# A recommendation tower on one NeuronCore: three more embedding tables read by one-hot products, and first-layer products behind the interactions

## The chip, the cores and the metric

The kernel runs on one core of a Trainium2 chip. The metric is the device time of one execution in microseconds (us), the median of several runs. Engines are named as the profile names them: PE (TensorE matmul; PEld its weight loads), DVE (VectorE), ACT (ScalarE), POOL (GpSimd), SP (SyncE, which here only issues transfers).

## The reference

For 512 samples, 26 embedding rows of 128 numbers are looked up, one in each of 26 tables (5 of 1000 rows, 14 of 1250, 6 of 12,500, 1 of 125,000). With the dense features they make 27 vectors a sample; all 351 pairwise dot products, with the dense features before and behind them, go through three layers, all in fp32.

```python
e = jnp.stack([tbl_0[ids[:, 0]], ..., tbl_25[ids[:, 25]]], axis=1)
combined = jnp.concatenate([dense[:, None, :], e], axis=1)
z = jnp.einsum('bfd,bgd->bfg', combined, combined)[:, iu0, iu1]   # 351 pairs
h = jnp.concatenate([dense, z, dense], axis=1)
h = jnp.maximum(h @ W_top1 + b_top1, 0.0)     # 607 -> 512
h = jnp.maximum(h @ W_top2 + b_top2, 0.0)     # 512 -> 256
y = h @ W_top3                                # 256 -> 1
```

## The kernel before

There are four tiles of 128 samples. What the interactions need is `feat`: 128 numbers (partitions) by sample by slot, one slot for each of the 27 vectors ("classes").

**One-hot tables.** Eight small tables, and a ninth for samples 256 to 511 alone (`LATE`), are read by matmul. A table comes in 8 or 10 chunks of 128 rows. SP loads it and its row of ids; ACT rounds it to a high part (`split_hi`, L384), DVE makes the rest as a low part (`split_lo`, L489); DVE makes most chunks' one-hot matrices of 128 x 512 (`make_hot`, L499), ACT one to three a table (L396, L402). PE multiplies each chunk's matrix with both parts (`hot_products`, L262, L263: two products of 512 columns a chunk), into one of two PSUM banks in turn, and ACT copies the class to `feat` (`keep_class`, L408, L409). Before the products of table q, PE waits until ACT has counted q copies (`hot_feat_ready`), so that the bank is free.

**Gathered tables.** POOL gathers rows of the other tables with one indirect transfer for each class and tile (L231), 70 in all, into a buffer for two tiles (`rows`). PE transposes them in groups of up to four (`turn_rows`, L274) into two PSUM buffers in turn, and ACT copies each group to `feat` (`keep_rows`, L422). Tables `FIRST_FILL` and `FILL` say between which steps a group is transposed.

**A tile's steps.** `gram_products` (L287): for each sample one product of 32 by 32 slots, 128 a tile (two records each in the trace), all into one PSUM tensor; seven classes stand twice in `feat`, so that every pair lies in reach. DVE transposes the result in blocks (L531) and packs the 351 pairs with three copies (L546); PE transposes them (`turn_pairs`, L299); DVE copies them out (L553). Layer 1 has one product with the dense features (`layer1_dense`, L310; L317 for the last block) and three with pairs (`layer1_pairs`, L320) for each of four blocks of 128 outputs; ACT and DVE apply bias and relu by turns. Layer 2 has eight products (L335), layer 3 two (L343). The dense operand of layer 1 is slot 0 of `feat`, so its columns lie 34 numbers apart. All order is written out by hand, with counting semaphores.

Of the kernel before, what the change touches and what calls it, by code (L numbers as in the profile page):

```python
# [3 lines left out]

# [12 lines left out]
P = 128  # L17
# [6 lines left out]
SLOTS = 34  # L24
STAT0, STAT = 2, 32
MOVING = 32
REPEATED = SLOTS - FEATURES

# [3 lines left out]
ONE_HOT = [5, 8, 11, 18, 24, 0, 2, 3]  # L32
LATE, LATE_FROM = 4, BATCH // 2
HOT = ONE_HOT + [LATE]
GATHERED = [n for n in range(TABLES) if n not in HOT] + [LATE]
CHUNK = P
TABLE_RING = 4


CLASS_FEATURE = [0] + [1 + n for n in ONE_HOT + GATHERED]  # L40
GATHER0 = 1 + len(ONE_HOT)
LATE_CLASS = FEATURES - 1

GROUPS = [list(range(c, min(c + 4, FEATURES))) for c in range(GATHER0, FEATURES, 4)]


def gathered_of(t, g):

    return [c for c in GROUPS[g] if c != LATE_CLASS or t * P < LATE_FROM]

FILL = [([], [1, 2], [3, 4])] + [([0, 1], [2, 3], [4])] * (TILES - 3) + [([0, 1], [2], [3, 4]), ([], [], [])]

FIRST_FILL = [[], [0], [1], [2], [3], [], [4], []]

ACT_CHUNKS = [1, 1, 1, 1, 1, 1, 2, 3, 1]
ACT_RING = 4
HOT_RING = 9  # L60

RECTS = [(2, 27, 1, 5, False), (2, 19, 6, 8, False), (21, 8, 6, 8, True)]
# [5 lines left out]
def pair_rows():  # L71

    rows = []
    for c0, nc_, k0, nk, _ in RECTS:
        for c in range(c0, c0 + nc_):
            for k in range(k0, k0 + nk):
                i, j = sorted((CLASS_FEATURE[c % FEATURES], CLASS_FEATURE[(c + k) % FEATURES]))
                rows.append(DIM + i * FEATURES - i * (i + 1) // 2 + j - i - 1)
    return rows


def dlrm_tower_kernel(nc, dense, ids, hot_ids, tables, w_dense, w_pairs, b1, w2, b2, w3, out):
# [3 lines left out]
    with ExitStack() as ctx:  # L86
# [6 lines left out]
        def sem(name):  # L93
            return ctx.enter_context(nc.semaphore(name))

        chunks_of = [tables[n].shape[0] // CHUNK for n in HOT]
        most_chunks = max(chunks_of)
        counts = sorted(set(chunks_of))

        ids_sb = sb("ids_sb", [P, TILES, TABLES], i32)  # L100
        hot_ids_sb = sb("hot_ids_sb", [CHUNK, len(HOT), BATCH], i16)
        table = sb("table", [CHUNK, TABLE_RING, most_chunks, DIM])
        table_hi = sb("table_hi", [CHUNK, 3, most_chunks, DIM], f32r)
        table_lo = sb("table_lo", [CHUNK, 2, most_chunks, DIM], f32r)
# [7 lines left out]
        rows = sb("rows", [P, 2, len(GATHERED), DIM])  # L112
        feat = sb("feat", [DIM, BATCH, SLOTS])
        gram = sb("gram", [P, MOVING, STAT])
# [12 lines left out]
        y_sb = sb("y_sb", [1, BATCH])  # L127

        rows_ps = ps("rows_ps", [P, 2, 4, P])
        gram_ps = ps("gram_ps", [P, P // 4, STAT])  # L130
        pairs_ps = ps("pairs_ps", [P, 4, P])
        dense_ps = ps("dense_ps", [P, TILES, P])
        h2_ps = ps("h2_ps", [P, H2C, 4 * P])
        y_ps = h2_ps[0:1, 0, P:2 * P]

        h1_ps = [dense_ps[:, 0, :], gram_ps[:, 0:4, :].rearrange("p a b -> p (a b)"),
                 gram_ps[:, P // 8:P // 8 + 4, :].rearrange("p a b -> p (a b)"), pairs_ps[:, 0, :]]
        hot_ps = [h2_ps[:, 1, :], pairs_ps[:, :, :].rearrange("p a b -> p (a b)")]

        ids_in, dense_in, w1_in, w2_in = sem("ids_in"), sem("dense_in"), sem("w1_in"), sem("w2_in")  # L140
        hot_ids_in = [sem(f"hot_ids_in_{q}") for q in range(len(HOT))]
        table_in = [sem(f"table_in_{q}") for q in range(len(HOT))]
        first_table_rest_in = sem("first_table_rest_in")
        gathered = [[sem(f"gathered_{t}_{g}") for g in range(len(GROUPS))] for t in range(TILES)]
        ident_zero, ident_ready = sem("ident_zero"), sem("ident_ready")
        row_no_int_ready, row_no_ready = sem("row_no_int_ready"), sem("row_no_ready")
        hi_ready, lo_ready, hot_ready, hot_used = sem("hi_ready"), sem("lo_ready"), sem("hot_ready"), sem("hot_used")
        distance_ready, act_hot_ready = sem("distance_ready"), sem("act_hot_ready")
        dense_turned, hot_done, hot_feat_ready = sem("dense_turned"), sem("hot_done"), sem("hot_feat_ready")
        w1x_ready = sem("w1x_ready")  # L150
        rows_turned, feat_ready = sem("rows_turned"), sem("feat_ready")
        gram_done, gram_ready, packed = sem("gram_done"), sem("gram_ready"), sem("packed")
# [5 lines left out]
        NG = len(GROUPS)  # L158

        def chunks(q):  # L160
            return chunks_of[q]

        def samples(q):
            return slice(0 if q < len(ONE_HOT) else LATE_FROM, BATCH)

# [11 lines left out]


        used_dve = [chunks_before(q) + k + 1 for q in range(len(HOT)) for k in range(dve_chunks(q))]
        used_act = [chunks_before(q) + k + 1 for q in range(len(HOT)) for k in range(dve_chunks(q), chunks(q))]  # L180

        block = ctx.enter_context(nc.Block())

        @block.sync
        def _(sp):
            sp.dma_start(ids_sb[:, :, :], ids.rearrange("(t p) f -> p t f", p=P)).then_inc(ids_in, 16)

            def load_table(q, parts=1):

                rows_of = tables[HOT[q]].rearrange("(p k) d -> p k d", p=CHUNK)  # L190
                sp.dma_start(hot_ids_sb[:, q, :], hot_ids[q:q + 1, :].partition_broadcast(CHUNK)
                             ).then_inc(hot_ids_in[q], 16)
# [5 lines left out]
            load_table(0, parts=2)  # L198
            load_table(1)
            sp.dma_start(dense_sb[:, :, :], dense.rearrange("(t p) d -> p t d", p=P)).then_inc(dense_in, 16)  # L200
            for q in range(2, TABLE_RING):
                load_table(q)
            for q in range(TABLE_RING, len(HOT)):
                sp.wait_ge(lo_ready, q - TABLE_RING + 2)
                load_table(q)
# [11 lines left out]
        def _(pool):  # L217
# [7 lines left out]
            for t in range(TILES):  # L225
                for g in range(NG):
                    if t >= 2:
                        pool.wait_ge(rows_turned, (t - 2) * NG + g + 1)
                    for c in gathered_of(t, g):
                        f = CLASS_FEATURE[c]  # L230
                        nc.gpsimd.indirect_dma_start(  # L231
                            rows[:, t % 2, c - GATHER0, :], None, tables[f - 1],
# [4 lines left out]
        def _(pe):  # L237
            def turn_dense():
                pe.wait_ge(ident_ready, 1)
                pe.wait_ge(dense_in, 16)  # L240
                for t in range(TILES):
                    last = nc.tensor.transpose(dense_ps[:, t, :], dense_sb[:, t, :], ident[:, :])
                last.then_inc(dense_turned, 1)

            def hot_products(q):
                if q >= 2:
                    pe.wait_ge(hot_feat_ready, q)
                for k in range(chunks(q)):
# [4 lines left out]
                    if k < dve_chunks(q):  # L253
                        at = dve_chunks_before(q) + k
                        pe.wait_ge(hot_ready, at + 1)
                        moving = hot[:, at % HOT_RING, samples(q)]
                    else:
                        at = act_chunks_before(q) + k - dve_chunks(q)
                        pe.wait_ge(act_hot_ready, at + 1)
                        moving = act_hot[:, at % ACT_RING, samples(q)]  # L260
                    rows_t = hot_ps[q % 2][:, samples(q)]
                    nc.tensor.matmul(rows_t, table_hi[:, q % 3, k, :], moving, start=k == 0, stop=False)  # L262
                    nc.tensor.matmul(rows_t, table_lo[:, q % 2, k, :], moving,  # L263
                                     start=False, stop=k == chunks(q) - 1).then_inc(hot_used, 1)

            def turn_rows(t, groups):
                for g in groups:
                    n = t * NG + g
                    group = gathered_of(t, g)
                    pe.wait_ge(gathered[t][g], 16 * len(group))  # L270
                    if n >= 2:
                        pe.wait_ge(feat_ready, n - 1)
                    for s, c in enumerate(group):
                        last = nc.tensor.transpose(rows_ps[:, n % 2, s, :], rows[:, t % 2, c - GATHER0, :], ident[:, :])  # L274
                    last.then_inc(rows_turned, 1)

            def gram_products(t):
                pe.wait_ge(feat_ready, (t + 1) * NG)
                if t == 0:
                    pe.wait_ge(hot_feat_ready, 1 + len(ONE_HOT))  # L280
                if t >= 1:
                    pe.wait_ge(h1_even, 2 * t)
                    pe.wait_ge(h1_odd, 2 * t)
# [314 lines left out]
```

## Time and profile before

| what | value |
|---|---|
| median of 3 runs | 122.71 us (122.22 to 122.74) |
| the profiled execution | 123.01 us, span 120.6 us |
| busy: PE, PEld | 94.6 us (78%), 80.2 us (66%) |
| busy: DVE, ACT, POOL | 54.2 us (45%), 66.6 us (55%), 77.2 us (64%) |
| mean granted TensorE clock | 0.943 |

The span runs from the first to the last instruction of the program; 2.4 us of the profiled execution lie around it. Matmul ends are modelled, so a busy PE isn't PE at its peak; a sum of busy times says nothing on which engine is waited for.

### The profile page before, as it was taken

The numbers are of one execution on the slowest core, as the hardware profiler recorded it, in microseconds if no ns is written. First come the engines' busy times: TensorE is split into PE (matmuls) and PEld (weight loads), VectorE is DVE, ScalarE is ACT, GpSimd is POOL, SyncE is SP. The second block draws the span as 40 slices with busy tenths as digits, with TensorE's granted clock in tenths as the row PEclk, the third lists the DMA queues.
The fourth block names the chain that finished last, engine by engine and source line by source line (L and its number), as shares of the span: only waits on it lengthen the run. The fifth ranks groups of instructions, "written<-read, shape, count | busy, mean of one in ns | idle before, by whom it ended". The sixth has DMA issues, their size and how long they took to land.

```text
span 120.6 us, 3384 instructions
## 1 busy us (share of the span) xinstructions
PE 94.6 (78%) x1478; PEld 80.2 (66%) x1478; DVE 54.2 (45%) x116; ACT 66.6 (55%) x89; POOL 77.2 (64%) x77
## 2 busy tenths in 40 slices
PE   0049998986707999998699995989986499939992
PEld 0037877855506788886699984779765399837890
DVE  2179992968795579476232110612123102006311
ACT  4087699999999949989026530773107041401212
POOL 2778787877777778776777767777677773000000
PEclk9999999999995599999999999999999558999999
DMA  2799997275899621121211212212122221000000
GB/s 40 254 305 355 374 319 277 56 276 109 307 254 234 186 56 41 31 58 49 64 50 44 71 49 65 49 44 65 49 67 53 53 56 44 5 0 5 0 0 1
DMA packets 7644, 13.31 MB, mean 110 GB/s; under 512 B 2446, under 2 KB 4622, under 8 KB 7630
## 3 DMA queue, kind: packets, MB, share of 16 engines
q1 hardware_dynamic: 5390, 8.51, 22.8%
q0 software_dynamic: 2240, 4.59, 13.7%
q8 instruction: 11, 0.18, 0.6%
q14 instruction: 3, 0.02, 0.1%
HBM read 13.10 MB, written 0.00 MB: 109 GB/s over the span
## 4 chain that ended last, share of the span: by engine, by line
PE 39%; POOL 32%; issue 12%; DMA 11%; ACT 2%; DVE 2%; POOLq 1%
POOL rows L231 32%; DMA rows<-tbl,ids_sb 9%; PE gram_ps L287 5%; PE pairs_ps L262 5%; PE pairs_ps L263 5%; PE gram_ps L320 4%; PE rows_ps L274 4%; PE h_ps L262 3%; PE h_ps L263 3%; PE dense_ps L320 2%; DMA ids_sb<-ids 2%; PE pairs_ps L320 2%; PE gram_ps L310 2%; PE h_ps L335 1%; PE pairs_ps L317 1%
## 5 line engine op out<-in xcount | busy, mean ns | idle before, releaser
L231 POOL DMA_INDIRECT rows<-tbl,ids_sb x70 | 76.5, 1093 | 22.7 <-issue 20.7
L499 DVE TENSOR_SCALAR hot<-hot_ids_sb,row_no 128x512 fp32r<-128x512 int16 (+1 forms) x68 | 27.8, 473 | 6.1 <-DMA hot_ids_sb<-hot_ids 3.6
L422 ACT COPY feat<-rows_ps 128x512 f32<-128x512 f32 (+2 forms) x20 | 19.9, 1041 | 11.0 <-PE rows_ps L274 11.0
L262 PE MATMUL h_ps<-hot,table_hi 128*128 128x512 f32 (+1 forms) x38 | 15.2, 408 | 8.0 <-DVE table_lo L489 7.6
L274 PE MATMUL rows_ps<-ident,rows 128*128 128x128 f32 x70 | 11.6, 296 | 9.3 <-DMA rows<-tbl,ids_sb 9.3
L287 PE MATMUL gram_ps<-feat 128*32 128x32 f32 x1024 | 13.1, 199 | 5.8 <-issue 4.8
L274 PEld LDWEIGHTS rows_ps<-ident,rows 128*128 128x128 f32 x70 | 8.5, 149 | 12.0 <-DMA rows<-tbl,ids_sb 10.9
L287 PEld LDWEIGHTS gram_ps<-feat 128*32 128x32 f32 x1024 | 10.9, 109 | 8.2 <-issue 6.9
L489 DVE TENSOR_TENSOR table_lo<-table,table_hi 128x1024 fp32r<-128x1024 f32 (+2 forms) x10 | 12.2, 1225 | 9.0 <-ACT table_hi L384 8.5
L263 PE MATMUL h_ps<-hot,table_lo 128*128 128x512 f32 (+1 forms) x38 | 14.6, 393 | 0.0
L262 PEld LDWEIGHTS h_ps<-hot,table_hi 128*128 128x128 f32 x38 | 7.9, 209 | 9.6 <-DVE table_lo L489 7.6
L384 ACT CAST table_hi<-table 128x1024 fp32r<-128x1024 f32 (+2 forms) x10 | 10.4, 1038 | 6.3 <-DMA table<-tbl 6.3
L262 PE MATMUL pairs_ps<-hot,table_hi 128*128 128x512 f32 x30 | 13.6, 453 | 0.0
L263 PE MATMUL pairs_ps<-hot,table_lo 128*128 128x512 f32 x30 | 13.0, 432 | 0.0
L531 DVE STREAM_TRANSPOSE gram<-gram_ps 128x1024 f32<-128x1024 f32 x4 | 5.0, 1250 | 17.7 <-PE gram_ps L287 17.7
L396 ACT ACTIVATE distance<-hot_ids_sb,minus_row_no 128x512 f32<-128x512 int16 x12 | 8.8, 730 | 0.1
L263 PEld LDWEIGHTS h_ps<-hot,table_lo 128*128 128x128 f32 x38 | 7.9, 207 | 1.3
L335 PE MATMUL h_ps<-h,w_sb 128*128 128x128 f32 x64 | 8.1, 278 | 0.0
L409 ACT COPY feat<-h_ps 128x512 f32<-128x512 f32 (+1 forms) x5 | 5.6, 1112 | 4.5 <-PE h_ps L263 4.5
L402 ACT ACTIVATE act_hot<-distance 128x512 fp32r<-128x512 f32 x12 | 7.6, 631 | 0.4
L440 ACT COPY y_sb<-h_ps 1x128 f32<-1x128 f32 x4 | 1.0, 255 | 12.1 <-PE h_ps L343 12.1
L335 PEld LDWEIGHTS h_ps<-h,w_sb 128*128 128x128 f32 x64 | 7.5, 192 | 0.1
(52 smaller groups left out, 112.0 us busy)
## 6 DMA issues: line engine op xcount, KB each, us to landing
table<-tbl SPq DMA_DIRECT2D x4, 640.0 KB, 6.6
table<-tbl SPq DMA_DIRECT2D x4, 512.0 KB, 7.7
hot_ids_sb<-hot_ids SPq DMA_DIRECT2D x9, 128.0 KB, 4.9
rows<-tbl,ids_sb POOLq DMA_INDIRECT x70, 3.2
w1p<-w_pairs SPq DMA_DIRECT2D x1, 702.0 KB
table<-tbl SPq DMA_DIRECT2D x2, 256.0 KB, 4.4
w1d<-w_dense SPq DMA_DIRECT2D x1, 512.0 KB
w_sb<-w SPq DMA_DIRECT2D x1, 512.0 KB
```

The costliest lines, as they stand in the source:

```text
L231: nc.gpsimd.indirect_dma_start(rows[:, t % 2, c - GATHER0, :], None, tables[f - 1], bass.IndirectOffsetOnAxis(ap=ids_sb[:, t, f - 1:f], ax ...
L262: nc.tensor.matmul(rows_t, table_hi[:, q % 3, k, :], moving, start=k == 0, stop=False)
L263: nc.tensor.matmul(rows_t, table_lo[:, q % 2, k, :], moving, start=False, stop=k == chunks(q) - 1).then_inc(hot_used, 1)
L274: last = nc.tensor.transpose(rows_ps[:, n % 2, s, :], rows[:, t % 2, c - GATHER0, :], ident[:, :])
L287: last = nc.tensor.matmul(gram_ps[32 * j:32 * j + STAT, i, 0:MOVING], feat[:, b, STAT0:STAT0 + STAT], feat[:, b, 0:MOVING], start=True, st ...
L320: last = nc.tensor.matmul(h1_ps[m], w1p[:, n, m * P:(m + 1) * P], pairs_t[:, n, :], start=False, stop=n == PAIR_TILES - 1)
L335: last = nc.tensor.matmul(h2_ps[:, m, 0:P], w2_sb[:, k, m * P:(m + 1) * P], h1[:, k, :], start=k == 0, stop=k == H1C - 1)
L384: nc.scalar.copy(table_hi[:, q % 3, first:end, :], table[:, q % TABLE_RING, first:end, :]).then_inc(hi_ready, 1)
L396: nc.scalar.activation(distance[:, :], hot_ids_sb[:, q, :], ACT.Abs, bias=minus_row_no[:, counts.index(chunks(q)), k:k + 1]).then_inc(dist ...
L422: nc.scalar.copy(own[:, :, c0:c0 + k].rearrange("d b s -> d s b"), rows_ps[:, n % 2, 0:k, :]).then_inc(feat_ready, 1)
L489: nc.vector.tensor_tensor(table_lo[:, q % 2, first:end, :], table[:, q % TABLE_RING, first:end, :], table_hi[:, q % 3, first:end, :], ALU. ...
L499: nc.vector.tensor_scalar(hot[:, n % HOT_RING, samples(q)], hot_ids_sb[:, q, samples(q)], row_no[:, counts.index(chunks(q)), k:k + 1], Non ...
```

## The change

Eleven tables instead of nine are read whole by one-hot products (the half table is gone), and 15 instead of 17 or 18 classes a tile are gathered: 60 gathers instead of 70. `rows` holds all four tiles, so no gather waits for a transpose. No class stands twice in `feat` (28 slots; the 28th is set to zero): a gram product now takes 32 numbers from a sample's slot 0 on against 26 slots, DVE transposes its two halves side by side, and two copies pack the pairs. `dense_t` is a second, contiguous form of the dense features for layer 1. The id rows come in three transfers (1, 3 and 7 rows), the first from ACT's queue. Layers 1 and 2 of a tile follow the gram products of the next one.

```diff
-ONE_HOT = [5, 8, 11, 18, 24, 0, 2, 3]
-LATE, LATE_FROM = 4, BATCH // 2
-ACT_CHUNKS = [1, 1, 1, 1, 1, 1, 2, 3, 1]
+ONE_HOT = [5, 8, 11, 18, 24, 0, 2, 3, 4, 6, 7]
+GATHERED = [n for n in range(TABLES) if n not in ONE_HOT]
+ACT_CHUNKS = [1] * len(ONE_HOT)
+ID_BATCHES = [(0, 1), (1, 4), (4, len(ONE_HOT))]
+FIRST_FILL = [[], [], [], [], [], [(0, 0)], [(0, 1), (0, 2)], [(0, 3)], [(1, 0)], [(1, 1)], [(1, 2)]]
+FILL = [([(1, 3)], []), ([(2, 0), (2, 1), (2, 2)], [(2, 3)]), ([(3, 0), (3, 1), (3, 2)], [(3, 3)]), ([], [])]
...
-        rows = sb("rows", [P, 2, len(GATHERED), DIM])
+        dense_t = sb("dense_t", [DIM, BATCH])
+        rows = sb("rows", [P, TILES, len(GATHERED), DIM])
...
-                    if t >= 2:
-                        pool.wait_ge(rows_turned, (t - 2) * NG + g + 1)
...
+            gram_products(0)
+            turn_rows(FILL[0][0])
+            turn_pairs(0)
+            turn_rows(FILL[0][1])
+            for t in range(1, TILES):
                 gram_products(t)
...
+                for m in range(H1C):
+                    layer1(t - 1, m)
+                layer2(t - 1)
+                turn_rows(FILL[t][0])
                 turn_pairs(t)
+                layer3(t - 1)
+                turn_rows(FILL[t][1])
+            t = TILES - 1
+            for m in range(H1C):
+                layer1(t, m)
+            layer2(t)
+            layer3(t)
...
+            def keep_dense():
+                act.wait_ge(dense_turned, 1)
+                src = turn_ps[:, :, :].rearrange("d t b -> d (t b)")
+                nc.scalar.copy(dense_t[:, :], src).then_inc(dense_t_ready, 1)
+                nc.scalar.copy(feat[:, 0:BATCH, 0], src).then_inc(hot_feat_ready, 1)
+
+            def keep_class(q):
+                act.wait_ge(hot_used, chunks_before(q + 1))
+                nc.scalar.copy(feat[:, 0:BATCH, 1 + q], hot_ps[q % 2]).then_inc(hot_feat_ready, 1)
...
+                if q == 1:
+                    keep_dense()
+                keep_class(q)
+                keep_rows(FIRST_FILL[q])
```

On ACT, from the third table's high part on (`h_ps`, `left_ps` are banks of table products; `dense_ps`, `turn_ps` hold the transposed dense features), this stood before:

```order
L384 CAST table_hi<-table 128x1024
L408 COPY feat<-dense_ps 128x512
L409 COPY feat<-dense_ps 128x512
L408 COPY feat<-h_ps 128x512
L409 COPY feat<-h_ps 128x512
L396 ACTIVATE distance<-hot_ids_sb,minus_row_no 128x512
L402 ACTIVATE act_hot<-distance 128x512
L384 CAST table_hi<-table 128x1024
```

And now:

```order
L358 CAST table_hi<-table 128x1024
L386 COPY feat<-left_ps 128x512
L369 ACTIVATE distance<-hot_ids_sb,minus_row_no 128x512
L375 ACTIVATE act_hot<-distance 128x512
L358 CAST table_hi<-table 128x1024
L381 COPY dense_t<-turn_ps 128x512
L382 COPY feat<-turn_ps 128x512
L386 COPY feat<-right_ps 128x512
L369 ACTIVATE distance<-hot_ids_sb,minus_row_no 128x512
```

The dense features' copies stood before the fourth table's high part (the L384 row behind the one-hot pair) and now stand behind it; the copy of each class is one instead of two.

On PE, ahead of the third tile's gram products, from the third tile's second pair of row groups on, before:

```order
L274 MATMUL rows_ps<-ident,rows 128x128 x8
L320 MATMUL dense_ps<-pairs_t,w1p 128x128 x3
L320 MATMUL gram_ps<-pairs_t,w1p 128x128 x6
L317 MATMUL pairs_ps<-feat,w1x 128x128
L320 MATMUL pairs_ps<-pairs_t,w1p 128x128 x3
L274 MATMUL rows_ps<-ident,rows 128x128
L335 MATMUL h_ps<-h,w_sb 128x128 x8
L287 MATMUL gram_ps<-feat 32x32 x128
```

And now, from the last block of the first tile's layer 1 on (L272 gram, L297 and L302 layer 1, L315 layer 2, L259 transposes of gathered rows, L282 of pairs, L322 layer 3):

```order
L297 MATMUL right_ps<-dense_t,w1x 128x128
L302 MATMUL right_ps<-pairs_t,w1p 128x128 x3
L315 MATMUL out_ps<-h,w_sb 128x128 x4
L315 MATMUL left_ps<-h,w_sb 128x128 x4
L259 MATMUL rows_ps<-ident,rows 128x128 x12
L282 MATMUL turn_ps<-ident,pairs 117x128 x3
L322 MATMUL out_ps<-h,w_sb 1x128 x2
L259 MATMUL rows_ps<-ident,rows 128x128 x3
L272 MATMUL gram_ps<-feat 32x26 x128
```

Before, layers 1 and 2 of the second tile stood between the row transposes and the third run of gram products; now layers 1 and 2 of the first tile come first, and behind them, up to the gram products, stand transposes (15 of rows, 12 of these in one run) and the two products of layer 3.

## Rows read from the trace of the kernel before

**Rows 1.** The page, part 2: PEclk is the granted TensorE clock, in tenths.

```profile
PEclk9999999999995599999999999999999558999999
```

**Rows 2.** The page, part 4: shares of the chain that ended last.

```profile
PE 39%; POOL 32%; issue 12%; DMA 11%; ACT 2%; DVE 2%; POOLq 1%
```

**Rows 3.** The chain in order of time: start us, us, what.

```profile
27.82 0.30 issue
28.12 8.66 DMA rows<-tbl,ids_sb
...
44.71 0.23 PE h_ps L262
...
49.01 0.23 PE h_ps L263
...
62.46 0.97 PE gram_ps L310 x4
...
63.76 0.87 PE rows_ps L274 x8
64.64 0.71 PE dense_ps L320 x6
...
93.46 2.51 DMA rows<-tbl,ids_sb
...
115.85 1.80 PE h_ps L335 x16
```

**Rows 4.** Stretches: us, busy us (and instructions) by engine, PEclk, DMA share, GB/s.

```profile
core 0: us, PE busy (x) PEld busy (x) DVE busy (x) ACT busy (x) POOL busy (x), PEclk, DMA share, GB/s
...
13.60:18.40 4.80, 4.40 (x23) 3.44 (x21) 4.70 (x10) 4.80 (x6) 4.19 (x3) 1.00 0.95 328
...
89.50:93.70 4.20, 3.06 (x21) 2.39 (x18) 1.89 (x4) 2.50 (x3) 3.07 (x4) 1.00 0.21 52
93.70:100.50 6.80, 5.06 (x25) 4.75 (x24) 0.91 (x2) 1.49 (x2) 5.28 (x6) 0.50 0.22 58
...
103.90:108.40 4.50, 2.56 (x257) 2.40 (x257) 0.00 (x0) 0.00 (x0) 0.00 (x0) 1.00 0.01 4
```

**Rows 5.** The timeline: start us, us, engine, what, idle before it.

```profile
13.22 1.05 ACT L384 CAST table_hi<-table 128x1024 fp32r<-128x1024 f32 x1 [1.89 <-DMA table<-tbl]
...
14.17 1.19 ACT L408 COPY feat<-dense_ps 128x512 f32<-128x512 f32 x1
...
18.07 0.81 ACT L396 ACTIVATE distance<-hot_ids_sb,minus_row_no 128x512 f32<-128x512 int16 x1
...
18.45 0.50 PE L262 MATMUL h_ps<-hot,table_hi 128*128 128x512 f32 x1 [0.45 <-ACT feat L409]
...
19.45 1.03 ACT L384 CAST table_hi<-table 128x1024 fp32r<-128x1024 f32 x1
...
31.02 1.49 DVE L489 TENSOR_TENSOR table_lo<-table,table_hi 128x1280 fp32r<-128x1280 f32 x1 [1.34 <-ACT table_hi L384]
...
32.44 3.65 DVE L499 TENSOR_SCALAR hot<-hot_ids_sb,row_no 128x512 fp32r<-128x512 int16 x9
...
64.24 2.09 ACT L422 COPY feat<-rows_ps 128x512 f32<-128x512 f32 x2 [1.59 <-PE rows_ps L274]
...
70.22 3.18 PE L287 MATMUL gram_ps<-feat 128*32 128x32 f32 x216
...
85.29 1.93 PE L287 MATMUL gram_ps<-feat 128*32 128x32 f32 x139
...
89.82 0.66 PE L274 MATMUL rows_ps<-ident,rows 128*128 128x128 f32 x4
...
90.52 1.12 ACT L422 COPY feat<-rows_ps 128x512 f32<-128x512 f32 x1 [0.33 <-PE rows_ps L274]
...
108.44 1.25 DVE L531 STREAM_TRANSPOSE gram<-gram_ps 128x1024 f32<-128x1024 f32 x1 [6.07 <-PE gram_ps L287]
```

**Rows 6.** The tile of gathered rows: gathers, ns min/median/max.

```profile
L231 POOL DMA_INDIRECT rows<-tbl,ids_sb x70: 940/945/2026, 3.1 to 99.7; - x70
```

More of the change, by code:

```diff
@@ L73, in pair_rows @@
     rows = []
[L74 to L77, printed above, removed]
+    for first, step, cols in RECTS:
+        for r in range(HALF):
+            for k in range(cols):
+                at = first + step * r + k - PITCH * r
+                pair = (r, at - FEATURES) if at >= FEATURES else (HALF + r, at)
+                i, j = sorted(CLASS_FEATURE[c] for c in pair)
                 rows.append(DIM + i * FEATURES - i * (i + 1) // 2 + j - i - 1)
@@ L241, in turn_dense @@
                 for t in range(TILES):
-                    last = nc.tensor.transpose(dense_ps[:, t, :], dense_sb[:, t, :], ident[:, :])
+                    last = nc.tensor.transpose(turn_ps[:, t, :], dense_sb[:, t, :], ident[:, :])
                 last.then_inc(dense_turned, 1)
@@ L301, in turn_pairs, with layer1 @@
                 last.then_inc(pairs_turned, 1)
-            def layer1_dense(t):
-                if t == 0:
+            def layer1(t, m):
+                if t == 0 and m == 0:
                     pe.wait_ge(w1_in, 48)
                     pe.wait_ge(w1x_ready, 1)
-                    pe.wait_ge(hot_feat_ready, 1)
-                pe.wait_ge(gram_ready, t + 1)
-                for m in range(H1C - 1):
-                    nc.tensor.matmul(h1_ps[m], w1x[:, m * P:(m + 1) * P], feat[:, t * P:(t + 1) * P, 0],
-                                     start=True, stop=False)
@@ L313, in layer1_pairs @@
-            def layer1_pairs(t):
-                pe.wait_ge(pairs_ready, t + 1)
-                for m in range(H1C):
-                    if m == H1C - 1:
-                        nc.tensor.matmul(h1_ps[m], w1x[:, m * P:(m + 1) * P], feat[:, t * P:(t + 1) * P, 0],
-                                         start=True, stop=False)
-                    for n in range(PAIR_TILES):
-                        last = nc.tensor.matmul(h1_ps[m], w1p[:, n, m * P:(m + 1) * P], pairs_t[:, n, :],
-                                                start=False, stop=n == PAIR_TILES - 1)
-                    last.then_inc(h1_done, 1)
@@ L324, in layer2 @@
-            def layer2(t, first=0, end=H1C):
+                    pe.wait_ge(dense_t_ready, 1)
+                if t >= 1 and m == 0:
+                    pe.wait_ge(h2_odd, t)
+                if t >= 1 and m == 1:
+                    pe.wait_ge(h1_odd, 2 * t)
+                if m >= 2:
+                    pe.wait_ge(h1_odd if m % 2 else h1_even, 2 * t + 1)
+                nc.tensor.matmul(h1_ps[m], w1x[:, m * P:(m + 1) * P], dense_t[:, t * P:(t + 1) * P],
+                                 start=True, stop=False)
@@ L325, in layer2 @@
+                if m == 0:
+                    pe.wait_ge(pairs_ready, t + 1)
+                for n in range(PAIR_TILES):
+                    last = nc.tensor.matmul(h1_ps[m], w1p[:, n, m * P:(m + 1) * P], pairs_t[:, n, :],
+                                            start=False, stop=n == PAIR_TILES - 1)
+                last.then_inc(h1_done, 1)
+            def layer2(t):
                 if t == 0:
                     pe.wait_ge(w2_in, 48)
-                    pe.wait_ge(hot_feat_ready, 3 + len(ONE_HOT))
@@ L328, in layer2 @@
-                if t >= 1 and first == 0:
-                    pe.wait_ge(h2_even, t)
-                    pe.wait_ge(h2_odd, t)
+                else:
                     pe.wait_ge(y_ready, t)
-                for k in range(first, end):
-                    pe.wait_ge(h1_odd if k % 2 else h1_even, 2 * t + k // 2 + 1)
-                    for m in range(H2C):
-                        last = nc.tensor.matmul(h2_ps[:, m, 0:P], w2_sb[:, k, m * P:(m + 1) * P], h1[:, k, :],
+                for m in range(H2C):
+                    for k in range(H1C):
+                        if m == 0:
+                            pe.wait_ge(h1_odd if k % 2 else h1_even, 2 * t + k // 2 + 1)
+                        last = nc.tensor.matmul(h2_ps[m], w2_sb[:, k, m * P:(m + 1) * P], h1[:, k, :],
@@ L440, in keep_y @@
                 nc.scalar.copy(y_sb[0:1, t * P:(t + 1) * P], y_ps).then_inc(y_ready, 1)
+            load_hot_ids(act, 0)
             split_hi(0, 0, 2)
@@ L521, in _ @@
             make_hot(0, 4, dve_chunks(0))
-            for q in range(1, len(HOT)):
-                if q == len(HOT) - 1:
+            for q in range(1, NQ):
+                if q == NQ - 1:
                     dve.wait_ge(w1_in, 48)
```

331 lines of the change are left out of this document (145 added, 186 removed).

## The prediction

> **What bounds the kernel now.** Read first the shares of the chain that ended last [rows 2]: POOL holds 32% and the landing of transfers 11%, PE 39%. So the gathers are the largest chain that isn't arithmetic. The chain in order of time shows where they bind. The landing of a gather issued at 28.12 stands in it with 8.66 us, that of one issued at 93.46 with 2.51, and at the end of both PE had nothing else to do [rows 3]. Elsewhere PE has other work. Then read the granted clock [rows 1]: it falls to half twice, and both times behind such a wait for rows; around 36 to 42 us, and from 93.7 to 100.5, a stretch with a clock of 0.50 [rows 4], 1.2 instead of 2.4 GHz. What the reader is to see: before, PE loses time to gathers, and then again to the clock; but its own products nearly fill the rest, with PE busy 3.06 to 4.40 us in stretches of 4.2 to 4.8 [rows 4]. If the gathers go away, PE's own order is next.
>
> **What the change removes.** Ten of 70 gathers go, and no gather waits for a buffer. A gather takes 0.945 us at the median [rows 6]; with 0.30 us of issue between two gathers [rows 3] that is 1.25. While DVE works nearly all the time, from 13.6 to 18.4, three gathers take 4.8 us, 1.6 each [rows 4]. Now DVE is busy up to about 60 us: 57 us / 1.6 = 35 gathers by then, the other 25 at 1.25 are issued by 91, and land 2.5 us later [rows 3], at 94. Below I find that PE wants the last group at about 97.5. So the gathers should leave the chain, with 3.5 us to spare.
>
> The Trainium skill ("SBUF — State Buffer", section "Who interferes with whom") says that a DVE instruction in a two-port mode and a GpSimd one lock each other out for the whole instruction, and that gathers from the POOL queue starve for it; this speaks against a change that keeps DVE busy for longer. The trace agrees that gathers slow down beside DVE (1.6 against 1.25), not that they stop: with DVE busy 4.70 of 4.80 us, three still went out.
>
> **What it adds: the table stage, step by step.** PE's first two tables stay as they are. Their end hangs on the table loads, and I leave it. The third table is different. PE waits for two counted copies before it; before, these were dense and first class, and PE started at 18.45 after waiting 0.45 us [rows 5]. Now the second count is the dense copy, and on ACT this stands behind the fourth table's high part. From rows 5: third table's high part at 13.22, what follows a high part starts 0.95 later (13.22 to 14.17), and I take this for a copy too; a one-hot pair takes 1.4 (18.07 to 19.45); a copy to `feat` is done 1.25 after its start. High part, class copy, pair, high part, dense_t, dense copy: 13.2 + 0.95 + 0.95 + 1.4 + 0.95 + 0.95 + 1.25 = 19.7. The fourth table also lies behind 11 id rows of 128 KB instead of four; 0.9 MB more at 328 GB/s [rows 4] is 2.7 us, of which some is hidden, since ACT didn't wait for this table before (19.45, no idle). So PE starts its third table between 19.7 and 21; I take 20.3. Before, PE was done with the second table and four transposes at 18.0 (18.45 less 0.45); now the dense transposes stand in place of these four, and no others, so it is done at some 17.7 and stands idle for 2.6 us.
>
> From there on PE: three tables of 16 products at 0.23, 11.1 us; six of 20 products, each 4.53 (44.71 to 49.01 and the last product's 0.23), 27.2 us; 23 row transposes of 0.11 (0.87 for eight), 2.5 us [rows 3]. That ends at 61.1. DVE needs 1.49 + 3.65 = 5.1 us for a table of ten chunks [rows 5] against PE's 4.53 + 0.44: over six tables it loses 1 us of its lead, and it may be nine matrices, 3.65 us, ahead. I take it to stay ahead; if it doesn't, the stage ends up to 1 us later. The last class copy (1.2, and 0.2 around it) ends the stage: gram products start at 62.5, which was 54.6 before. The half table that ran behind the first gram, 2.6 us, is in it.
>
> **The tiles.** One run of gram products takes 4.5 us, of which PE is busy 2.56 [rows 4]; the rest is PE without instructions to run, which 26 columns instead of 32 don't mend. Bounds are 3.6 to 5.2; I take 4.5. First tile: to 67.0, then DVE's two half transposes (416 of 1024 elements, 0.51 each by the 1.25 of one [rows 5]), two copies of 351 elements together, 0.43 at the same rate, and 0.35 between the steps, 1.8 in all; the pair transposes 0.4: second gram at 69.3. This is 8.8 us earlier in the tile than before, since layers 1 and 2 come later.
>
> From one gram run to the next, counted from the end of the gram G. Layer 1 is 16 products of 0.235 (0.71 for three), 3.75. The dense products take this too and not the 0.48 of the strided form (0.97 for two) [rows 3]; that gives back 1 us a tile, but only where PE is what one waits for. Layer 2, eight products, 1.85 [rows 3] with 0.05: G + 5.6. DVE's pack of 1.8 lies beside it. Only now PE transposes the next rows, and ACT copies them: the first copy begins 0.70 after the transposes (89.82 to 90.52), and copies follow at 1.05 (2.09 for two) [rows 5]. Three copies end at G + 9.5, the short copy of y and the fourth, of three rows, at 10.6; PE, which has little left to do, waits. So the next gram starts at G + 10.7, a period of 15.2. Before, the same 15.1 passed from the second gram to the third (70.22 to 85.29 [rows 5]), with 17 rows and the strided products in it. So the tiles don't get shorter. Third gram 84.5, fourth 99.7, end 104.2.
>
> **The tail.** Behind the fourth gram stand layers 1 and 2 of the third tile, which were done before: 5.6 us, to 109.8. Pair transposes 0.35; layer 3 of the third tile waits for DVE's relu, to 110.9; layer 1, 3.75; layer 2, 1.85: 116.5. From the end of layer 2 (115.85 + 1.80 = 117.65) the span ran 2.95 us to 120.6 [rows 3]: 119.5. Before, the fourth gram started at 103.9 [rows 4]; the 4.2 us that it gains here are eaten by 3 us more of tail.
>
> **The clock.** Between the end of layer 2 and the next gram, 5 us, PE has only transposes and two small products. Before, the clock fell at 93.7, after a stretch of 4.2 us in which PE was busy 3.06 with eight transposes and three dense products [rows 4]. I expect a fall in one or two of these gaps. Unknown cost: nothing if the wait for ACT hides it; at most 2.5 us, half of the 5.06 that PE did at half clock last time [rows 4]. Gram runs half idle anyway, so I take 1.2 us.
>
> The Trainium skill ("TensorE: Matmul & The Clock Gate", section "Part 4: PE-mode transpose") holds that transposes don't count as work for the clock gate. By that every gap here would count as idle, and the clock would fall in both: 2.4 us instead of 1.2, a span of 121.9, which still lies in the forecast's own range. No row here separates transposes from the products beside them.
>
> **The sum.** 20.3 + 11.1 + 27.2 + 2.5 + 1.4 = 62.5; + 6.8 = 69.3; + 2 x 15.2 = 99.7; + 4.5 + 5.6 + 0.35 + 0.75 + 3.75 + 1.85 + 2.95 = 119.5; + 1.2 = 120.7. Around the span lie 2.4 us: 123.1, against 123.0 of the profiled execution; this lay 0.3 above the median, so 122.8 against 122.7.
>
> **Rivals.**
> - *No pause, shorter gaps (faster).* If PE starts its third table near 18.5 as before, DVE sets the pace and the stage ends about 1.5 us earlier; if copies to 28 slots take 0.85 instead of 1.05, each gap loses 0.8; if the clock holds, 1.2. Together 120.7 - 1.5 - 1.6 - 1.2 = 116.4, in time 118.5. For it speaks that ACT waited 1.89 us for the third table [rows 5], so that smaller transfers ahead may help; against it, that nothing shortens a copy. It decides when the third table starts before 19.3.
> - *The pause costs the clock (slower).* PE idle for 2.6 us or more may be enough to lose the clock, as the wait for the rows that landed at 36.8 did [rows 1, 3]. Then some 12 to 16 products take twice their 0.23 [rows 3], 2.8 to 3.7 us more, on the chain but for what DVE's pace hides; with 2.9 of it 123.6, in time 125.7 against the median. Against it: the fall before 36.8 stands behind a landing of 8.66 us, a much longer wait. It decides when the pause is over 3.5 us.
> - *The gathers still bind: the change doesn't do what it says.* If a gather beside DVE takes 2.0 us instead of 1.6 (the longest took 2.03 without issue [rows 6]), only 28 are out at 60, and the last lands at 102.5; fourth gram at 104.2, end at 125.2 with the clock's share, in time 127.3. Against it speaks the 1.6 of the busiest stretch [rows 4]. It decides above 1.8 us a gather. By the rule of the Trainium skill named above ("SBUF — State Buffer", "Who interferes with whom"), with full blocking, it would go this way and further.
>
> **Chances.** Forecast 45%, no pause 26%, clock in the pause 17%, gathers 12%. A run of three tells a change from none at about 0.5%, 0.6 us. The forecast's own range is 121.4 to 124.4; of its 45, 8 lie faster, 20 within 0.5%, 17 slower, since its unknown costs lie above more than below. Faster 8 + 26 = 0.34, same 0.20, slower 17 + 17 + 12 = 0.46. The range reaches from between the faster rival and the forecast, 119.3, to between the two slower ones, 126.4, and leaves out 2 in 10.
>
> **What would show it.** Right: POOL's last gather issued by 92 and no PE wait for rows; PE idle before the third table's products, released by ACT's dense copy; gram starts 15 us apart with PE waiting for ACT's copies; PEclk half in a slice near a gap. Wrong: PE waiting for `hot` matrices from DVE all through the table stage, gram runs under 3.6 us, or a last gram that starts before 97 or waits for a gather.

## The result, and the profile after

The changed kernel takes 125.97 us (median; 125.17 to 127.59) against 122.72 (122.22 to 124.53) on the same chip: ratio 1.0283, interval 1.0228 to 1.0339. It is slower by 2.8%. Ratios here and below compare the faster executions of each kernel; the profiles of e3, e4 and e9 (marked * below) are of executions over 1.5% above the fastest of their kernel, and only durations and waits are read from them. The profiled execution of the changed kernel took 125.17, with a span of 123.4.

From its page, the span, the granted clock by slices and the chain's shares by engine:

```profile
span 123.4 us, 3445 instructions
PEclk9999999999999999999997555599999999999999
PE 79%; issue 8%; ACT 5%; DMA 4%; DVE 2%; SPq 0%
```

Against [rows 1, 2]: POOL is gone from the chain, and no landing of rows stands in it. PE is now 79% of it. The clock falls once, not twice, but for twice as long, from 66.37 to 80.02: 13.65 us. Before, each of the two falls lasted 6.83 us (columns as in [rows 4]):

```profile
35.68:42.51 6.83, 5.68 (x16) 4.62 (x17) 4.20 (x8) 6.73 (x9) 5.53 (x5) 0.50 0.86 201
93.70:100.53 6.83, 5.09 (x25) 4.78 (x24) 0.91 (x2) 1.49 (x2) 5.31 (x6) 0.50 0.22 58
```

So both kernels spend as long at half clock, and that time doesn't set them apart. The busy time by stages of the changed kernel shows where its fall is (gram run, wait for the pack, gram run, layers 1 and 2 of the tile before, rows, and so on):

```profile
61.41:66.95 5.54, 3.84 (x257) 3.13 (x258) 0.00 (x0) 0.86 (x1) 4.06 (x5) 0.95 0.20 50
66.95:69.85 2.90, 1.76 (x7) 1.12 (x6) 1.81 (x4) 0.86 (x1) 2.29 (x3) 0.50 0.24 68
69.85:76.92 7.07, 4.59 (x258) 4.26 (x257) 0.56 (x1) 0.00 (x0) 5.24 (x7) 0.50 0.20 51
76.92:84.02 7.10, 7.10 (x51) 7.10 (x51) 2.51 (x6) 1.10 (x3) 5.41 (x6) 0.78 0.22 58
84.02:88.62 4.60, 2.83 (x23) 1.98 (x21) 0.91 (x2) 3.94 (x5) 3.55 (x4) 1.00 0.21 57
88.62:93.43 4.81, 3.69 (x257) 3.04 (x257) 0.00 (x0) 0.00 (x0) 3.59 (x5) 1.00 0.23 58
93.43:99.02 5.59, 5.59 (x50) 5.59 (x51) 2.42 (x6) 1.10 (x3) 3.26 (x4) 1.00 0.20 53
99.02:103.63 4.61, 2.84 (x24) 1.99 (x21) 0.91 (x2) 3.94 (x5) 0.00 (x0) 1.00 0.00 0
103.63:108.62 4.99, 2.56 (x257) 2.42 (x257) 0.00 (x0) 0.00 (x0) 0.00 (x0) 1.00 0.02 3
```

The second gram run takes 7.07 us at a clock of 0.50 (1.2 GHz), the third 4.81 at 1.00 (2.4 GHz); the layers of the first tile take 7.10 at 0.78, those of the second 5.59 at 1.00. The last gram run begins at 103.63, against 103.9 before [rows 4]. So what the changed kernel is slower by lies behind that point, where layers 1 and 2 of the third tile now stand: 19.7 us to the end instead of 16.7. PE on its timeline, at the third table and at the last gap (answering to [rows 5]):

```profile
16.74 0.60 PE L229 MATMUL turn_ps<-ident,dense_sb 128*128 128x128 f32 x4
19.02 0.50 PE L248 MATMUL left_ps<-hot,table_hi 128*128 128x512 f32 x1 [1.68 <-ACT feat L382]
...
102.14 0.55 PE L259 MATMUL rows_ps<-ident,rows 128*128 128x128 f32 x3
103.63 0.55 PE L272 MATMUL gram_ps<-feat 128*32 128x26 f32 x42 [0.94 <-ACT feat L393]
```

PE waits for ACT's dense copy before the third table, and for ACT's last row copy before a gram run, as foretold; for gathers it waits nowhere. POOL's gathers in the first 60 us, and on its timeline the longest (answering to [rows 6]):

```profile
L218 POOL DMA_INDIRECT rows<-tbl,ids_sb x30 | 46.5, 1549 | 12.2 <-issue 8.8 <-DMA ids_sb<-ids 3.3
...
14.45 3.60 POOL L218 DMA_INDIRECT rows<-tbl,ids_sb  x1 [0.30 <-issue]
```

Thirty gathers are out by 60 us; before it was 38 in the same time:

```profile
L231 POOL DMA_INDIRECT rows<-tbl,ids_sb x38 | 46.3, 1217 | 12.9 <-issue 11.3 <-DMA ids_sb<-ids 1.7
```

### The profile page after: what moved, and what is told of

It reads as the page before. It is cut to its first block, busy times and chain, and to the rows that moved or that the text cites. A ratio compares the mean times of both kernels' runs of the same rounds, so it can differ in the third digit from the quotient of the medians.

```text
span 123.4 us, 3445 instructions
## 1 busy us (share of the span) xinstructions
PE 99.3 (80%) x1508; PEld 84.5 (68%) x1508; DVE 65.3 (53%) x141; ACT 60.9 (49%) x80; POOL 75.6 (61%) x67
## 4 chain that ended last, share of the span: by engine, by line
PE 79%; issue 8%; ACT 5%; DMA 4%; DVE 2%; SPq 0%
PE gram_ps L272 12%; PE left_ps L248 11%; PE left_ps L249 11%; PE right_ps L248 9%; PE right_ps L249 8%; PE rows_ps L259 5%; PE left_ps L302 5%; PE right_ps L302 5%; DMA table<-tbl 4%; ACT feat L393 3%; PE out_ps L315 3%; PE left_ps L315 3%; PE left_ps L297 2%; PE right_ps L297 2%; PE out_ps L322 2%
## 5 line engine op out<-in xcount | busy, mean ns | idle before, releaser
L458 DVE TENSOR_SCALAR hot<-hot_ids_sb,row_no 128x512 fp32r<-128x512 int16 x89 | 36.6, 477 | 2.4 <-DMA hot_ids_sb<-hot_ids 2.4
L248 PE MATMUL left_ps<-hot,table_hi 128*128 128x512 f32 x48 | 20.6, 429 | 8.9 <-DVE table_lo L448 7.2
L272 PE MATMUL gram_ps<-feat 128*32 128x26 f32 x1024 | 14.7, 205 | 10.4 <-issue 7.9
L272 PEld LDWEIGHTS gram_ps<-feat 128*32 128x32 f32 x1024 | 12.6, 120 | 13.0 <-issue 10.3
L393 ACT COPY feat<-rows_ps 128x512 f32<-128x512 f32 (+1 forms) x16 | 16.9, 1119 | 7.7 <-PE rows_ps L259 7.4
L249 PE MATMUL left_ps<-hot,table_lo 128*128 128x512 f32 x48 | 20.0, 417 | 0.0
L248 PEld LDWEIGHTS left_ps<-hot,table_hi 128*128 128x128 f32 x48 | 9.8, 205 | 11.2 <-DVE table_lo L448 7.2
L448 DVE TENSOR_TENSOR table_lo<-table,table_hi 128x1280 fp32r<-128x1280 f32 (+2 forms) x12 | 15.1, 1260 | 2.0 <-ACT table_hi L358 1.0
L248 PE MATMUL right_ps<-hot,table_hi 128*128 128x512 f32 x41 | 16.2, 394 | 0.0
L249 PE MATMUL right_ps<-hot,table_lo 128*128 128x512 f32 x41 | 16.0, 390 | 0.0
L358 ACT CAST table_hi<-table 128x1280 fp32r<-128x1280 f32 (+2 forms) x12 | 12.9, 1077 | 4.2 <-DMA table<-tbl 4.1
L259 PE MATMUL rows_ps<-ident,rows 128*128 128x128 f32 x60 | 9.2, 283 | 1.7 <-ACT feat L393 1.7
L259 PEld LDWEIGHTS rows_ps<-ident,rows 128*128 128x128 f32 x60 | 7.1, 144 | 3.4 <-issue 2.5
```

What stands on the lines that cost most here:

```text
L248: nc.tensor.matmul(hot_ps[q % 2], table_hi[:, q % HI_RING, k, :], moving, start=k == 0, stop=False)
L249: nc.tensor.matmul(hot_ps[q % 2], table_lo[:, q % LO_RING, k, :], moving, start=False, stop=k == chunks(q) - 1).then_inc(hot_used, 1)
L272: last = nc.tensor.matmul(gram_ps[32 * j:32 * j + STAT, i, 0:MOVING], flat_feat[:, b * SLOTS:b * SLOTS + STAT], feat[:, b, 0:MOVING], star ...
L358: nc.scalar.copy(table_hi[:, q % HI_RING, first:end, :], table[:, q % TABLE_RING, first:end, :]).then_inc(hi_ready, 1)
L393: nc.scalar.copy(feat[:, t * P:(t + 1) * P, c0:c0 + k].rearrange("d b s -> d s b"), rows_ps[:, n % 2, 0:k, :]).then_inc(feat_ready, 1)
L448: nc.vector.tensor_tensor(table_lo[:, q % LO_RING, first:end, :], table[:, q % TABLE_RING, first:end, :], table_hi[:, q % HI_RING, first:e ...
```

## The experiments

All but e11 start from the changed kernel. The columns: time and ratio to the kernel before on the same chip; starts of the first and last gram run, span, end of the last gather and mean clock of the profiled execution.

| | us | ratio, interval | first | last | span | gathers | clock |
|---|---|---|---|---|---|---|---|
| after | 125.97 | 1.0283, 1.0228–1.0339 | 61.4 | 103.6 | 123.4 | 97.6 | 0.945 |
| e1 | 127.78 | 1.0397, 1.0233–1.056 | 61.6 | 103.9 | 124.9 | 100.6 | 0.932 |
| e2 | 128.45 | 1.0378, 1.015–1.0606 | 64.4 | 105.6 | 126.5 | 102.5 | 0.973 |
| e3* | 129.05 | none | 64.1 | 106.2 | 128.0 | 103.1 | 0.920 |
| e4* | 128.0 | none | 62.7 | 107.4 | 128.4 | 100.4 | 0.907 |
| e5 | 126.01 | 1.0296, 1.016–1.0432 | 61.6 | 104.2 | 123.4 | 64.1 | 0.945 |
| e6 | 126.42 | 1.0308, 1.0153–1.0464 | 59.6 | 101.5 | 122.4 | 97.9 | 0.944 |
| e7 | 128.48 | 1.0475, 1.0361–1.0588 | 60.1 | 107.2 | 126.6 | 104.0 | 0.973 |
| e8 | 127.39 | 1.0346, 1.0198–1.0495 | 61.0 | 105.3 | 126.1 | 87.4 | 0.919 |
| e9* | 131.3 | 1.0518, 1.0376–1.0661 | 60.2 | 111.4 | 130.0 | 104.1 | 0.908 |
| e10 | 130.95 | 1.0596, 1.0475–1.0716 | 60.0 | 108.8 | 128.2 | 102.0 | 0.947 |
| e11 | 116.82 | 0.953, 0.9464–0.9595 | 51.5 | 97.6 | 115.1 | 69.9 | 0.970 |
| e12 | 110.32 | 0.9027, 0.8975–0.9078 | 47.0 | 88.0 | 107.6 | 62.5 | 0.984 |

**What gathers cost: e5, e11, e12.** Theory: the gathers have left the chain, and tables and clock took what that gave. Rival: they still bind.

```diff
-for c in GROUPS[g]:                       # POOL
+for c in GROUPS[g][::2]:
-rows[:, t, c - GATHER0, :], ident[:, :])  # PE
+rows[:, t, c - s % 2 - GATHER0, :], ident[:, :])
```

> Edit: of each group of four gathered rows (three in the last) only the first and third are fetched, and each is transposed twice: 32 gathers instead of 60, everything else as in the changed kernel; the output is then not the reference's. If gathers beside DVE are what is near the chain (the changed kernel's 60th was issued at 97.6, in other kernels of the same order at up to 103.1, and wanted at 102.1), PE never waits for rows, the runs lie closer together, and the fast ones lie 0.5 to 2 us below the changed kernel's 126, near 124.5: the clock's share stays. If the gathers have left the chain, nothing moves by more than 0.5 us. If gathers were all that is wrong, the time falls to 121 or less.

> Edit on the kernel before: of each group only the first and third row are fetched, and each is transposed twice; the output is then not the reference's. If gathers held the kernel before, as its chain says (POOL 32%, two waits for rows of 4.2 and 1.7 us with a fall of the clock behind each), it becomes 6 to 10 us faster, near 114. If other work, DVE's pack or PE's own products, was as late at those places, it gains under 3 us.

```diff
-ONE_HOT = [5, 8, 11, 18, 24, 0, 2, 3, 4, 6, 7]
+ONE_HOT = [5, 8, 11, 18, 24, 0, 2, 3]     # with five groups a tile in FIRST_FILL and FILL
```

> Edit: e5 (of each group only the first and third row are fetched, 36 gathers here) with eight one-hot tables instead of eleven, so that the three last tables of 5.25 us each leave PE and DVE, and five row groups a tile instead of four; the order of the changed kernel stays. It stands against the kernel before with half its gathers (116.8), which has eight tables and a half. If the three tables are what the change pays with, 15.7 us go, two groups more come into the table stage (1.2) and one copy more into each gap (1.1 each), and the time is 110 to 114: the changed order by itself is then worth 3 us or more. If the order is what costs (gram runs behind each other, layers in the tail, the clock), the time is 116 or more.

The chain's shares by engine of e5, e11 and e12:

```profile
PE 78%; issue 9%; ACT 5%; DMA 3%; DVE 2%; SPq 0%
```

```profile
PE 43%; ACT 27%; issue 16%; DMA 7%; SPq 3%; DVE 1%; ACTq 0%
```

```profile
PE 75%; ACT 9%; issue 9%; DMA 4%; DVE 1%; SPq 0%
```

With half the gathers the changed kernel keeps its time (1.0296 against 1.0283): at its pace they bind no more. The kernel before gains 4.7%, 5.8 us, and PE no longer waits for rows in it, so all that could be won there by fewer gathers was 5.8 (I had expected 6 to 10). Between these two stands e12, within the 110 to 114 foretold: the new order with eight tables is 6.5 us better than e11. What the order alone gives stays open, since e11 has half a table more (2.6 us at the prediction's price) and 6.8 instead of 3.4 us at half clock. Three tables more, e5 against e12, cost 15.7. The steps -5.8, -6.5 and +15.7 make +3.4, against 3.25 measured; as each is the difference to the next kernel, their sum says only that e5 and the changed kernel take the same time, and it is the single steps that show what gathers and tables are worth. The chips differ, so each holds to about 1 us; some 2.5 of the 15.7 is the clock, which fell for 3.4 us in e12 and for 13.65 in e5 (an estimate: some 4 for the long fall, as found below, less the 1.6 that a fall of 3.4 cost in e2).

**What slows a gather: e8.** On DVE:

```diff
-nc.vector.tensor_scalar(hot[:, n % HOT_RING, :], hot_ids_sb[:, q, :],
+cols = BATCH if n < HOT_RING else P
+nc.vector.tensor_scalar(hot[:, n % HOT_RING, 0:cols], hot_ids_sb[:, q, 0:cols],
```

> Edit: as e1, and from the tenth on DVE writes only the first 128 of the 512 columns of each one-hot matrix, so that its instructions are as many but far shorter; the output is then not the reference's. If DVE's work is what makes gathers slow in the table stage (30 and 28 issued by 60 us, single ones of 3 to 5 us), over 38 are issued by 60 us, none takes over 2.5 us, and the last is issued before 90. If something else holds them up (the table transfers, the ids), 26 to 31 are issued by 60 us as now. PE's own pace stays; the first gram run starts near 60.

Other than this text says, the kernel that ran doesn't hold e1's edit; it stands against the changed kernel alone. Its gathers in the first 60 us:

```profile
L218 POOL DMA_INDIRECT rows<-tbl,ids_sb x38 | 44.1, 1160 | 14.4 <-issue 11.3 <-DMA ids_sb<-ids 3.2
```

As many DVE instructions, but shorter: 38 gathers instead of 30, at 1.16 us instead of 1.55, none over 2.22, and the last issued at 86.5. So DVE's work is what slows them. The time didn't fall, which agrees with e5; the clock fell three times here.

**The clock: e2, e4.** Theory: a clock fall in the first gram run costs 4 us.

```diff
+keep_busy(4)                              # products of 512 columns into out_ps
 gram_products(0)                          # +keep_busy(1) in each quarter
 turn_rows(FILL[0][0])
+keep_busy(5)
```

> Edit: 13 products of 512 columns, whose results nobody reads, on PE: four ahead of the first gram run, one in each quarter of it, five while DVE packs. If the clock fell at 66.37 since PE does little in and behind the first gram run, it now holds: the second gram run takes about 4.9 us instead of 7.0, the layers of the first tile 5.6 instead of 7.1, and the time falls by 2.5 to 3.5 us to 122.5 to 123.5, with some 1.2 us paid for the products in the gram run. If the fall hangs on the stall in the gram run alone, or costs nothing on the chain, the clock falls anyway, or the time stays within 1 us of the changed kernel or rises by the price of the products.

Busy time by stages of e2: first gram run, second, layers of the first tile, layers of the second:

```profile
64.44:70.53 6.09, 5.20 (x262) 3.84 (x262) 0.00 (x0) 0.32 (x1) 4.57 (x6) 1.00 0.23 57
73.06:78.14 5.08, 3.47 (x258) 2.91 (x257) 0.56 (x1) 0.00 (x0) 3.86 (x5) 1.00 0.21 55
78.14:83.74 5.60, 5.60 (x51) 5.60 (x51) 2.51 (x6) 1.10 (x3) 4.38 (x5) 1.00 0.23 61
...
93.77:100.99 7.22, 7.22 (x50) 7.22 (x51) 2.51 (x6) 1.10 (x3) 5.41 (x6) 0.76 0.21 56
```

The stages came out as expected: the clock holds, the second gram run takes 5.08 (7.07 after), the layers 5.60 (7.10). From second to third gram run it is 15.3 us instead of 18.8. The time missed, at 128.45: PE waited twice for rows in the table stage (1.34 and 1.27 us), so that the first gram run began 3.0 later, and the clock fell later, from 93.84 and from 110.9, at 1.6 us of layers each. So the price of the fall is shown by stages and not in the time, and keeping PE busy in one place didn't hold the clock elsewhere.

```diff
-gram_ps[32 * j:32 * j + STAT, i, 0:MOVING], ..., feat[:, b, 0:MOVING],
+gram_ps[32 * j:32 * j + STAT, i, :], ..., flat_feat[:, b * SLOTS:b * SLOTS + STAT],
```

> Edit: the gram products move 32 columns again, as before the change, instead of 26; nothing reads the six more. If a gram run is set by the supply of instructions, it keeps its length (4.8 to 5.6 at full clock) and the time stays within 0.5 us unless the clock changes; if by the columns, each run is longer by up to 0.6 us and the time by 2 us. If the narrower products are what lost the clock in the first gram run, it holds with 32 columns and the time falls by 3 us or more.

With 32 columns the last gram run takes 4.66 at full clock (4.99 after): columns don't set its length. The clock fell at 67.9 all the same, and in e11, with 32 columns, at 72.2, in a gram run too. The narrower products aren't what lost it.

**PE's order: e1, e6, e3, e7.**

```diff
-pe.wait_ge(hot_feat_ready, q)
+pe.wait_ge(hot_feat_ready, 1 if q == 2 else q)
```

> Edit: the third table's products wait for the first class copy alone (count 1) and no more for the dense copy. If PE sets the pace of the table stage, the 1.7 us that it stands idle before 19.02 go, the first gram run starts near 59.8 instead of 61.41, and the time is 1.3 to 1.7 us below that of the changed kernel (near 124.5), as long as the clock falls as it did. If DVE's matrices set the pace, PE waits for `hot` or `table_lo` later, the first gram run starts after 61.0, and the time falls by under 0.4 us.

PE's timeline of e1 at the end of the table stage:

```profile
58.18 0.39 PE L249 MATMUL left_ps<-act_hot,table_lo 128*128 128x512 f32 x1
61.04 0.66 PE L259 MATMUL rows_ps<-ident,rows 128*128 128x128 f32 x4 [2.47 <-DMA rows<-tbl,ids_sb]
```

Neither: the third table starts at 17.24, PE keeps the 1.6 us to the last table's last product (58.18, after 59.80), and then waits 2.47 us for the 27th gather, which ended at 59.4 here and at 54.8 in the changed kernel. So the gathers lie right behind the chain. The time shows no gain (1.0397).

e6 puts each row group of the table stage one table later, with e1's edit:

> Edit: as e1 (the third table waits for the first class copy alone), and the row groups of the table stage each stand one table later, so that the group which PE waited for in e1 is transposed behind the first gram run. If PE's order and the gathers together set the stage's end, PE now runs from 17.3 without a wait, the first gram run starts at 59.5 to 60.0 instead of 61.41, and the time is 1.2 to 1.8 us below the changed kernel's, if the last gathers, wanted 1.5 us earlier, don't take it back at the fourth gram run (then under 0.5 us). If DVE sets the stage's pace, the first gram run starts after 61.

The first gram run starts at 59.61, as foretold, now with DVE's matrices in the chain:

```profile
PE 48%; DVE 33%; issue 9%; ACT 5%; DMA 4%; SPq 0%
```

The span is 1.0 shorter than that of the changed kernel; the ratio doesn't tell them apart.

```diff
 for m in range(H1C):
+    if m % 2 == 0:
+        turn_rows(FILL[t][0][m // 2:m // 2 + 1])
     layer1(t - 1, m)
+turn_rows(FILL[t][0][2:])
 layer2(t - 1)
-turn_rows(FILL[t][0])
```

> Edit: the next tile's row groups are transposed between the first-layer products and copied between the relus, instead of all behind the second layer; the work is the same. If ACT's copies behind the second layer set the gap between gram runs, the period from the third to the fourth gram run falls from 15.0 to about 13, that from the second to the third by as much, and the time by 3.5 to 4.5 us, unless PE then waits for the last gathered rows (transposed at 102.1 and landed near 99 in the changed kernel), which would leave 2 to 3 us. If PE's own products fill the gap, or relus come late behind the copies and hold the layers up, the periods stay within 0.5 us and the time within 1 us.

> Edit: e6 and e3 together (rows of the next tile transposed and copied among the first layer's products). If the order were all that matters, the fourth gram run would start 5.5 us earlier, near 98, and the time would be near 120.5. If the gathers bind, as the 60th is issued at 97.6 at best and 103 in other runs, lands 2.5 later and needs a transpose and a copy of 1.7 together, the fourth gram run starts between 102 and 107 behind a wait for rows, and the time stays within 1 us of e6's.

Both run into the gathers. The chain's shares by engine of e7 (POOL has 61% in e3), and in it the landing that releases the last row group:

```profile
POOL 63%; issue 16%; PE 12%; DMA 5%; POOLq 1%; ACT 1%; DVE 0%
```

```profile
103.05 2.59 DMA rows<-tbl,ids_sb
```

These two orders of PE bring nothing: they only meet the gathers sooner. e3's time stays inconclusive (125.54 to 130.41).

**The tail: e9, e10.** On e6's order the third tile's layers go ahead of the last gram run, on PE, ACT and DVE:

```diff
+for m in range(H1C):
+    layer1(TILES - 2, m)                  # with rows (3, 2) in the middle
+layer2(TILES - 2)
+layer3(TILES - 2)
+turn_rows([(3, 3)])
 gram_products(TILES - 1)
```

> Edit: e6, and the third tile's three layers stand ahead of the last gram run again, as before the change, with two row groups of the last tile between them. If the 5.6 us of layers behind the last gram run are pure tail, the end comes 13.5 to 15 us after the last gram run begins instead of 19.8. That run can't begin before the last gathered rows are landed, transposed and copied (60th gather issued at 98 to 104 in these kernels, plus 4.2), so it begins at 102 to 108, and the time is 119 to 124.5, against 126 of the changed kernel and 122.7 of the kernel before. If the layers only move and PE has no idle time ahead of the last run that takes them, the last run begins 5 us later than in e6 (106.5) without waiting for rows, and the time is within 1 us of e6's.

> Edit: e9, and products of 256 columns whose results nobody reads, only where PE waits anyway: six ahead of the first gram run, ten while DVE packs behind it, eight ahead of the last gram run and fourteen while DVE packs behind it. If the clock falls because of those waits, it falls less often than in e9 and the time is 1 to 2 us lower, since the last tile runs at full clock. If it falls in the gram runs themselves, the falls stay and the time is that of e9 within 0.7 us, or up to 1 us more.

e9's last gram run starts at 111.4, later than foretold: PE had already waited 2.31 us for rows ahead of the third run, at 87.09, and the clock was half from 86.99 to 97.23. From there to the end it took 18.6, of which half clock from 117.71 made 3.0 in layer 1 (6.85 instead of 3.84) and 0.4 in transposes: 15.2 without, just above the 13.5 to 15 expected. So the layers are tail; but between the third run and the last PE waited for no rows, so that the layers only moved. In e10 the clock still fell three times, in gram runs and layers, for 13.65 us in all (23.90 in e9's profile): filling the waits doesn't hold it. The times of the two don't differ clearly.

## Why the prediction was right and wrong

The forecast of no measurable change was wrong, at 122.8 against 125.97, and its own range ended at 124.4; the whole range, to 126.4, holds it, and slower had the largest chance, mostly from rivals. That is luck in part: neither slower rival came about as described, and the 125.7 of the one on the clock is near because the clock cost about as much at another place. By steps, in the profiled execution:

- *Third table at 20.3 behind a pause of 2.6, released by the dense copy.* Right releaser; 19.02 and 1.68, since ACT's chain was 1.3 us earlier. The rival that this pause costs the clock fell: the clock held until 66.37.
- *PE paces the table stage, first gram run at 62.5.* 61.41. Right.
- *A gram run takes 4.5.* The first took 5.54, over the bound of 5.2, which makes 1.0; the full-clock ones 4.81 and 4.99, within the bounds. That six columns less mend nothing was right (e4).
- *Second gram run 6.8 later.* 8.4: that 1.0, and 0.6 for pair transposes at half clock (0.99 against 0.59 in e2) and DVE's half transposes (0.62 instead of 0.51 each).
- *Period 15.2, set by ACT's copies.* 15.0 from the third to the fourth run, with 0.94 of waiting for ACT. Right. From the second to the third 18.8.
- *Tail 19.8 from the last gram run.* 19.7. Right.
- *Clock, 1.2 us, bound 2.5.* This is the step that failed. I placed short falls in the gaps and argued that gram runs are half idle anyway. The fall came in the first gram run and covered the second and part of the layers: 18.8 - 15.3 = 3.5 us by e2, and 0.4 to 0.6 in the transposes, some 4. The gram run isn't idle enough to hide it: 7.07 against 5.08. By these durations alone the time would be near 122 without it, and near 123.4 with the wait for gathers named next, both estimates; the forecast's own range would have held either. The falls of the kernel before were read loosely too: they begin at 35.68, within a wait of PE for rows of 4.43 us (the 8.66 is the landing's length), and at 93.70, ahead of the landing of 95.97 and not behind it.
- *Gathers off the chain with 3.5 us to spare.* Off the chain, yes (e5), but not by this working. The 1.6 us a gather is a misread row: three gathers overlap the stretch, but one of them began ahead of it. From start to start the three take 5.9 us, 1.97 each:

```profile
12.83 1.28 POOL L231 DMA_INDIRECT rows<-tbl,ids_sb  x1 [0.30 <-issue]
14.41 2.03 POOL L231 DMA_INDIRECT rows<-tbl,ids_sb  x1 [0.30 <-issue]
16.75 1.68 POOL L231 DMA_INDIRECT rows<-tbl,ids_sb  x1 [0.30 <-issue]
18.73 0.94 POOL L231 DMA_INDIRECT rows<-tbl,ids_sb  x1 [0.30 <-issue]
```

In the changed kernel a gather of the table stage took 1.55 + 0.30 = 1.85 us, above the 1.8 at which the rival of binding gathers was to decide: the ten removed are nearly eaten by eight fewer issued by 60 us. The last ended at 97.6 instead of 91 + 1, in other kernels of this order at up to 104. It landed at 99.51, 2 us behind the 97.5 at which PE was to want it. PE came at 102.14, because the clock had cost it some 4 us; that it waited for nothing is luck. Had the clock held, some 1.4 of those 4 would have gone into a wait for rows. In e1 and e2 PE took the last rows only 0.25 and 0.08 us after they had landed.

Deviations from the 119.5 without clock: -1.1 + 1.6 + 3.6 - 0.2 + 0.0 = 3.9, which is 123.4.

The Trainium skill ("SBUF — State Buffer", "Who interferes with whom") on locked-out gathers agrees with the runs further than I weighed it: single gathers of 3.6 us here and up to 5.3 in e3, e7, e9 and e10 stand beside DVE's stretches, and shorter DVE work frees them (e8). That a lock is the reason no run shows. What I drew from "TensorE: Matmul & The Clock Gate", "Part 4: PE-mode transpose", that the clock falls in both gaps, the rows contradict: both gaps (84.02 and 99.02) stand at 1.00.

What stays open: why the clock falls in one gram run and holds in the next. Over the profiles of the changed kernel and of e1 to e12 it falls 29 times, and 24 of the falls begin in a gram run or at most 1.1 us behind its end; the two of the kernel before do not. From execution to execution of one kernel the mean clock differs (0.932 to 0.973 in e7), and no profile here held it throughout. No kernel with all gathers beat the one before.

## What to carry to other kernels

Before work is taken off a chain, leave half of it out and time that: here it bounded the gain at 5.8 us, less than what three added tables cost. Price what replaces it on every engine, also by what its load does to the work that remains. Before you take a rate from a stretch of a trace, count what starts in it and not what overlaps it. And in a kernel like this a clock term belongs to every long run of small products with what follows it, at the durations that a trace shows at half clock, not only to gaps.

## What the runs showed of the hardware

Gram runs hold stalls in which PE waits for nothing that the profile shows. Two rows of the changed kernel's chain, in the first and second run:

```profile
65.12 1.36 issue
...
71.72 1.21 issue
```

Such stalls add up to 7.1 us over the four runs (4.8 before). Of 12 fetches of 16 KB on the instruction queue five begin inside a gram run (at 64.10, 70.03, 74.05, 89.88 and 105.32; a sixth, at 93.29, at the very end of one), and 2.3 to 2.9 us behind each of the five PE resumes from such a stall. In e12's last run the fetch came ahead of the run (87.23 against 87.95): PE resumed at 89.56, again 2.3 behind it, stalled for only 0.29, and the run took 2.86 us. The Trainium skill ("Runtime: NRT & Kernel Launch", "Instruction fetch mechanics") calls the cost of crossing such a block mostly hidden. In these runs of short products it isn't, if the fetch is the cause, which no run tested.
